# Finding five instead of three of 25 tiles of table rows by bf16 one-hot products

## What was changed

- The tiles that TensorE finds go from 3 to 5 of 25, and the gathers from 22 to 20.
- After the first layer, VectorE splits the table in SBUF into three bf16 parts whose sum is the f32 table, laid out feature by feature. The one-hots become bf16. In place of 7 f32 matmuls for each tile there are 21 bf16 ones, all added up in one PSUM bank.
- The products' outputs take five banks. To make room, the accumulator of the softmax (`acc`) is one tile in PSUM instead of two that alternate.
- The picked rows are laid out so that the sum over 14 reads neighbouring elements.
- The one-hots' activations have 640 columns instead of 384; a few scratch tiles move.

```diff
-PT = 3
+PT = 5
 GT1 = BT - PT
 PC = PT * P
 BC = BJ * TW
+SPLITS = 3
...
-        picked = [prod_f[:, picked_at + i * BC:picked_at + (i + 1) * BC].rearrange("p (a w) -> p a w", a=BJ)
+        picked = [prod_f[:, picked_at + i * BC:picked_at + (i + 1) * BC].rearrange("p (w a) -> p w a", a=BJ)
                   for i in range(2)]
...
-        acc_f = [tpw[i][:, 0:TW * BT] for i in range(2)]
-        acc = [a.rearrange("p (f t) -> p f t", t=BT) for a in acc_f]
+        acc_f = tpw[0][:, 0:TW * BT]
+        acc = acc_f.rearrange("p (f t) -> p f t", t=BT)
...
-        found = [bank(2), bank(5), hid[:, 0, :]]
+        found = [bank(2), bank(3), bank(4), bank(5), hid[:, 0, :]]
...
                     for g in range(NBATCH):
-                        mm = pe.matmul(found[i][:, 0:BC], hot[k][:, g, i * P:(i + 1) * P],
-                                       h1[:, g * BJ:(g + 1) * BJ, :].rearrange("p j w -> p (j w)"),
-                                       start=g == 0, stop=g == NBATCH - 1)
+                        for s in range(SPLITS):
+                            mm = pe.matmul(found[i][:, 0:BC], hot[k][:, g, i * P:(i + 1) * P], split(s, g),
+                                           start=g == 0 and s == 0, stop=g == NBATCH - 1 and s == SPLITS - 1)
                     mm.then_inc(found_ready, 1)
...
                 dve.sem_inc(h1_ready, 1)
+                whole = h1[:, js, :].rearrange("p j w -> p w j")
+                hi, mid, lo = (split(s, b).rearrange("p (w j) -> p w j", j=BJ) for s in range(SPLITS))
+                rest = picked[0]
+                link(dve.tensor_copy(hi, whole))
+                link(dve.tensor_tensor(rest, whole, hi, ALU.subtract))
+                link(dve.tensor_copy(mid, rest))
+                dve.tensor_tensor(lo, rest, mid, ALU.subtract).then_inc(splits_ready, 1)
...
-                    dve.tensor_tensor(picked[i % 2], found[i][:, 0:BC].rearrange("p (a w) -> p a w", a=BJ),
-                                      mask[:, k, i, :].unsqueeze(2).to_broadcast([P, BJ, TW]), ALU.mult).then_inc(found_used, 1)
+                    dve.tensor_tensor(picked[i % 2], found[i][:, 0:BC].rearrange("p (w a) -> p w a", a=BJ),
+                                      mask[:, k, i:i + 1, :].to_broadcast([P, TW, BJ]), ALU.mult).then_inc(found_used, 1)
...
-                    dve.tensor_reduce(ring[:, k, GT1 + i, :], picked[i % 2].rearrange("p a w -> p w a"), AX, ALU.add).then_inc(picked_ready, 1)
+                    dve.tensor_reduce(ring[:, k, GT1 + i, :], picked[i % 2], AX, ALU.add).then_inc(picked_ready, 1)
```

More of the change, by code:

```diff
@@ L52 @@
 BC = BJ * TW
+SPLITS = 3
 ROUND = 12582912.0
-assert NBATCH * BJ == NJ and BC <= 512 and PT <= 3
+assert NBATCH * BJ == NJ and BC <= 512 and PT <= 5
 TPAD = (ITERS + 1) * SLOTS * GT
@@ L111, in build, with split @@
         filled = big[:, 2 * T:3 * T]
+        split_lo = big[:, 3 * T:3 * T + NJ * TW // 2].bitcast(BF16)
         dstf = sb("dstf", [P, T])
         keep = sb("keep", [P, T])
-        xs_f = sb("xs", [P, max(NJ * D, FIRSTS)])
-        xs = xs_f[:, 0:NJ * D].rearrange("p (j d) -> p j d", d=D)
+        xs_f = sb("xs", [P, max(NJ * TW, FIRSTS)])
+        xs = xs_f[:, 0:NJ * TW].rearrange("p (j w) -> p j w", w=TW)[:, :, 0:D]
+        result = xs_f[:, 0:NJ * D].rearrange("p (j d) -> p j d", d=D)
+        split_hm = xs_f[:, 0:NJ * TW].bitcast(BF16)
+        def split(s, g):
+            if s == 2:
+                return split_lo[:, g * BC:(g + 1) * BC]
+            return split_hm[:, (2 * g + s) * BC:(2 * g + s + 1) * BC]
         idx = sb("idx", [P, SLOTS, GT], I32)
-        early = sb("early", [P, max(2 * SLOTS * HC + SLOTS * GT * XW, (4 + 2 * NBATCH) * PC)])
+        early = sb("early", [P, max(2 * SLOTS * HC + SLOTS * GT * XW, (4 + NBATCH) * PC)])
         rad = early[0:2 * NB, 0:SLOTS * HC].rearrange("p (k c) -> p k c", k=SLOTS)
         hid2 = early[:, SLOTS * HC:2 * SLOTS * HC].rearrange("p (b c) -> p b c", b=2)
-        rows = early[:, 2 * SLOTS * HC:2 * SLOTS * HC + SLOTS * GT * XW].rearrange("p (k t c) -> p k t c", k=SLOTS, t=GT)
+        rows_end = 2 * SLOTS * HC + SLOTS * GT * XW
+        rows = early[:, 2 * SLOTS * HC:rows_end].rearrange("p (k t c) -> p k t c", k=SLOTS, t=GT)
         near = [early[:, i * PC:(i + 1) * PC] for i in range(2)]
         qb = [early[:, (2 + i) * PC:(3 + i) * PC] for i in range(2)]
-        hot = [early[:, 4 * PC + i * NBATCH * PC:4 * PC + (i + 1) * NBATCH * PC].rearrange("p (g e) -> p g e", g=NBATCH)
-               for i in range(2)]
+        hot = [early[:, 4 * PC + i * (NBATCH * PC // 2):4 * PC + (i + 1) * (NBATCH * PC // 2)].bitcast(BF16)
+               .rearrange("p (g e) -> p g e", g=NBATCH) for i in range(2)]
         hid1 = sb("hid1", [P, HC])
@@ L143, in build @@
         state = sb("state", [P, D])
-        v_f = sb("v_f", [P, max(FIRSTS // 2, 3 * BJ * D, 2 * BLOCKS * PT + 3 * PC)])
+        v_f = sb("v_f", [P, max(FIRSTS // 2, 3 * BJ * D, 2 * PC)])
         v = [v_f[:, i * BJ * D:(i + 1) * BJ * D].rearrange("p (j d) -> p j d", d=D) for i in range(3)]
         amod = sb("amod", [P, BLOCKS * PT])
-        rounded = v_f[:, 0:BLOCKS * PT]
-        src_pe_i = v_f[:, BLOCKS * PT:2 * BLOCKS * PT]
-        row_at = 2 * BLOCKS * PT
+        assert rows_end + 2 * BLOCKS * PT + PC <= (4 + NBATCH) * PC
+        rounded = early[:, rows_end:rows_end + BLOCKS * PT]
+        src_pe_i = early[:, rows_end + BLOCKS * PT:rows_end + 2 * BLOCKS * PT]
+        row_at = 0
         row_i32 = v_f[0:BLOCKS + 2, row_at:row_at + PC]
         row_q = v_f[0:BLOCKS + 2, row_at + PC:row_at + 2 * PC]
-        rounded_row = v_f[0:BLOCKS + 2, row_at + 2 * PC:row_at + 3 * PC]
+        rounded_row = early[0:BLOCKS + 2, rows_end + 2 * BLOCKS * PT:rows_end + 2 * BLOCKS * PT + PC]
         mask = sb("mask", [P, 2, PT, BJ])
@@ L256, in build @@
         qb_in = [sem(f"qb_in{i}") for i in range(2)]
-        near_ready, hot_ready = sem("near_ready"), sem("hot_ready")
+        splits_ready, near_ready, hot_ready = sem("splits_ready"), sem("near_ready"), sem("hot_ready")
         found_ready, found_used = sem("found_ready"), sem("found_used")
@@ L524, in find_rows @@
                     for g in range(NBATCH):
-                        mm = pe.matmul(found[i][:, 0:BC], hot[k][:, g, i * P:(i + 1) * P],
-                                       h1[:, g * BJ:(g + 1) * BJ, :].rearrange("p j w -> p (j w)"),
-                                       start=g == 0, stop=g == NBATCH - 1)
+                        for s in range(SPLITS):
+                            mm = pe.matmul(found[i][:, 0:BC], hot[k][:, g, i * P:(i + 1) * P], split(s, g),
+                                           start=g == 0 and s == 0, stop=g == NBATCH - 1 and s == SPLITS - 1)
                     mm.then_inc(found_ready, 1)
-            pe.wait_ge(h1_ready, NBATCH)
+            pe.wait_ge(splits_ready, NBATCH)
             find_rows(0, 0)
@@ L651, in exponents @@
                 act.wait_ge(block_step, b * BLOCK_STEPS + 6)
-                act.activation(acc[k][:, D, :], diff[:, 1, :], ACT.Exp).then_inc(exp_ready, 1)
+                act.activation(acc[:, D, :], diff[:, 1, :], ACT.Exp).then_inc(exp_ready, 1)
                 act.activation(enter1[:, :], diff[:, 0, 0:1], ACT.Exp)
@@ L1049, in softmax_block @@
                 for f in range(0, D, MUL):
-                    ins = dve.tensor_tensor(acc[k][:, f:f + MUL, :].rearrange("p f t -> p t f"),
-                                            acc[k][:, D, :].unsqueeze(2).to_broadcast([P, BT, MUL]),
+                    ins = dve.tensor_tensor(acc[:, f:f + MUL, :].rearrange("p f t -> p t f"),
+                                            acc[:, D, :].unsqueeze(2).to_broadcast([P, BT, MUL]),
                                             ring[:, k, :, f:f + MUL], ALU.mult)
@@ L1056, in softmax_block @@
                 dve.wait_ge(decay_ready, b + 1)
-                first = acc[k][:, :, 0]
+                first = acc[:, :, 0]
                 dve.scalar_tensor_tensor(out=first, in0=got[1 - k][:, :, BT - 1], scalar=enter1[:, :], in1=first,
@@ L1062, in softmax_block @@
                     part = slice(f * BT, min(f + PART, TW) * BT)
-                    ins = dve.tensor_tensor_scan(got_f[k][:, part], decay_f[:, part], acc_f[k][:, part], 0.0,
+                    ins = dve.tensor_tensor_scan(got_f[k][:, part], decay_f[:, part], acc_f[:, part], 0.0,
                                                  ALU.mult, ALU.add)
@@ L1122, in _ @@
                 link(dve.tensor_tensor(vv[1], vv[0], h1[0:P, js, 0:D], ALU.add))
-                layernorm(xs[0:P, js, :]).then_inc(out_ready, 1)
+                layernorm(result[0:P, js, :]).then_inc(out_ready, 1)
                 dve.wait_ge(out_ready, b + 1)
```

## What the kernel has to compute

```python
s_src = h @ attn_w[:d]
s_dst = h @ attn_w[d:]
e = s_src[src] + s_dst[dst]
e = jnp.where(e >= 0, e, LEAKY_SLOPE * e)
m = jax.ops.segment_max(e, dst, num_segments=N)
ex = jnp.exp(e - m[dst])
denom = jax.ops.segment_sum(ex, dst, num_segments=N)
alpha = ex / denom[dst]
out = jax.ops.segment_sum(h[src] * alpha[:, None], dst, num_segments=N)
```

## The kernel as it stood

| | |
|---|---|
| time, median of 3 runs | 8091.43 us (8087.29 to 8095.44) |
| the profiled execution | 8086.3 us, span 8084.5 us |
| TensorE matmul busy | 5239.5 us (65%) |
| VectorE busy | 4828.7 us (60%) |
| ScalarE busy | 3062.7 us (38%) |
| GpSimd busy | 6069.4 us (75%) |
| chain that ended last | GpSimd 62%, issue 27%, DMA 5%, VectorE 3%, ScalarE 2% |
| granted TensorE clock, mean | 0.774 |

### Profiler output for the unedited kernel

The page is one execution under the profiler, slowest core; times in us unless marked ns, Lnnn a source line. Parts: engine busy times, 40 slices in busy tenths (PEclk is TensorE's granted clock), DMA queues, the critical chain, the costliest instruction groups (busy, mean ns, idle before and its releaser), DMA issues.

```text
span 8084.5 us, 63123 instructions
## 1 busy us (share of the span) xinstructions
PE 5239.5 (65%) x13796; PEld 2930.0 (36%) x13796; DVE 4828.7 (60%) x8100; ACT 3062.7 (38%) x4929; POOL 6069.4 (75%) x6281
## 2 busy tenths in 40 slices
PE   6676666766766766767661566766766666766660
PEld 3444444444444444444440233333333333333330
DVE  7888888888888888888872333333333333333332
ACT  3444444444444444333320243343343343343440
POOL 6777777777777777777767777777777777777776
PEclk7777777777777777777765787888888888888875
DMA  3111111111111111111110122222222222222221
GB/s 87 37 36 35 35 37 36 35 35 38 36 35 38 36 35 38 35 36 35 36 45 17 36 39 36 36 39 36 36 39 36 36 39 36 36 39 36 36 39 24
DMA packets 324610, 300.45 MB, mean 37 GB/s; under 512 B 169444, under 2 KB 285218, under 8 KB 323794
## 3 DMA queue, kind: packets, MB, share of 16 engines
q0 software_dynamic: 200800, 133.58, 13.1%
q1 hardware_dynamic: 123794, 166.71, 6.4%
HBM read 189.09 MB, written 110.73 MB: 37 GB/s over the span
## 4 chain that ended last, share of the span: by engine, by line
POOL 62%; issue 27%; DMA 5%; DVE 3%; ACT 2%; SPq 1%; POOLq 0%; DVEq 0%; PE 0%; ACTq 0%
POOL prod L383 32%; POOL early L383 26%; POOL msgs L383 2%; DMA idx<-in_src 2%; DMA early<-in_x_wide,idx 2%; ACT sums L598 1%; POOL starts L387 1%; DVE red L806 1%; POOL dst_row L383 1%; DVE red L804 1%; DVE msgs L842 0%; ACT hv L558 0%; SPq L317 0%; DVE prod L792 0%; DVE prod L787 0%
## 5 line engine op out<-in xcount | busy, mean ns | idle before, releaser
L383 POOL DMA_INDIRECT early<-in_x_wide,idx x3126 | 3065.1, 981 | 980.6 <-issue 954.9
L383 POOL DMA_INDIRECT prod<-table,idx x2750 | 2611.0, 949 | 838.5 <-issue 838.5
L525 PE MATMUL tpw<-sums,early 128*128 128x462 f32 x3500 | 1666.6, 641 | 1195.3 <-ACT early L678 1076.9
L482 PE MATMUL tpw<-w3s,early 128*128 128x256 f32 x6252 | 1844.1, 455 | 141.7 <-DVE prod L792 141.3
L482 PEld LDWEIGHTS tpw<-w3s,early 128*128 128x128 f32 x6252 | 1384.0, 229 | 733.4 <-DVE prod L792 279.1
L525 PEld LDWEIGHTS tpw<-sums,early 128*128 128x128 f32 x3500 | 769.8, 224 | 2090.9 <-issue 2081.0
L1027 DVE TENSOR_TENSOR score<-prod,big 128x25 f32<-128x25 f32 x125 | 24.8, 199 | 2159.1 <-DMA prod<-table,idx 2159.1
L475 PE MATMUL hid<-hid,w2s 128*128 128x384 f32 x1044 | 545.9, 610 | 1083.7 <-ACT hid L545 1082.4
L551 ACT ACTIVATE early<-hid,b2s 64x384 f32<-64x384 f32 x1044 | 599.0, 574 | 865.3 <-PE hid L471 858.4
L804 DVE TENSOR_REDUCE red<-prod 128x144 f32<-128x1152 f32 x521 | 702.3, 1348 | 17.6 <-DMA starts<-msgs 13.2
L652 ACT ACTIVATE tpw<-diff 128x25 f32<-128x25 f32 x125 | 24.4, 195 | 1809.9 <-DVE diff L1046 1809.9
(11 more groups left out here) (160 smaller groups left out, 4406.5 us busy)
## 6 DMA issues: line engine op xcount, KB each, us to landing
scan<-prod SPq DMA_DIRECT2D x125, 425.0 KB, 2.5
early<-in_x_wide,idx POOLq DMA_INDIRECT x3126
scan<-sums SPq DMA_DIRECT2D x130, 384.0 KB, 2.7
prod<-table,idx POOLq DMA_INDIRECT x2750, 2.4
early<-qrows SPq DMA_DIRECT2D x126, 192.0 KB, 4.0
early<-in_radial_t SPq DMA_DIRECT2D x262, 48.0 KB
big<-in_sh SPq DMA_DIRECT2D x1, 5904.0 KB, 30.6
idx<-in_src SPq DMA_DIRECT2D x262, 6.0 KB, 1.7
```

Of the source, the lines that this page charges most:

```text
L383: return pool.indirect_dma_start(out=dest, out_offset=None, in_=source, in_offset=bass.IndirectOffsetOnAxis(ap=index, axis=0))
L482: mm = pe.matmul(tpw_v(b)[:, t, :], hid2[:, b, at:at + P], w3s[:, :], start=True, stop=True)
L525: mm = pe.matmul(found[i][:, 0:BC], hot[k][:, g, i * P:(i + 1) * P], h1[:, g * BJ:(g + 1) * BJ, :].rearrange("p j w -> p (j w)"), start=g ...
```

## Forecast, written ahead of the run

The prediction took GpSimd's back-to-back gathers to bound the attention stage, with the other engines' added work fitting below 25.1 us a block. It summed 8091 - 313 (gathers removed) + 3 (splitting the table) = 7781 us, range 7765 to 7850.

## Timing with the edit

Faster: a run takes 3.6% less time than it did.

The changed kernel takes 7800.88 us (median of 4 runs, 7799.53 to 7802.29) against 8089.36 us for the kernel before on the same chip (4 runs). The ratio is 0.9644 with a 95% interval of 0.9632 to 0.9656: 288.5 us less.

A forecast was written before the change was run, and what follows sets the result against it.

The forecast's parts named there:

- two gathers of 1.254 us in each of 125 blocks: Attention stage: GpSimd's gathers alone set the pace; taking two from each block saves 313 us, new pace 25.1 us.
- half of an f32 pass: TensorE, attention stage: a bf16 product was expected to take 0.20 us; 105 fit if one takes under 0.239 us.
- 22.6 us of TensorE's work: TensorE per attention block: 21 us for 105 bf16 products plus 1.6 us of slower first passes, to fit into 25.1 us.
- 14.2 us allowed in proportion to the columns: ScalarE per attention block: 14 one-hot activations of 614 and 599 ns grow to 640 columns, at most 14.2 us.
- VectorE's five picks of a block: VectorE, attention stage: at most 5 x (977 + 640) ns, about 8 us.
- about 5 us of slack: Attention stage: the chain from a block's rows through one-hots, products and pick spans two blocks and keeps this slack.
- The strongest other way: TensorE, attention stage: bf16 product takes 0.40 us, 42 us per block, kernel some 9900 us; slower overall had 0.11.
- The step that was mis-sized: Outside the attention stage: splitting the table falls into a wait for the scatters; 3 us allowed.

## Afterwards

### Why the prediction was right, and where it was off

The measured 7800.88 us lie in the range of 7765 to 7850 us, 20 us above the 7781 us given.

**The main cause.** The attention stage runs at the pace of GpSimd's gathers, 1.25 us each, and the change takes two of 22 out of every block. A block went from 27.52 to 24.97 us, and 124 intervals of 2.55 us make the 316 us that the stage gained. With three tiles found and 22 gathers again, but everything else of the change kept, a block took 27.47 us and the kernel 8091 us: bf16, the new pick and the single accumulator bring nothing by themselves. With 21 gathers and f32 products a block took 26.27 us. The prediction forecast 313 us from two gathers of 1.254 us in each of 125 blocks. That was right within 1%, with a little luck: 248 gathers of 1.251 us are 310 us, and the other 6 us come from gathers of 1.249 us (24.97 / 20) in the profile after, where the profile before has 1.251 (27.52 / 22). That difference isn't the change's: with a third of the bf16 products left out it was 1.251 again (25.02 / 20).

**Whether TensorE's work fits.** The prediction took a bf16 product as half of an f32 pass (one of the two records of an f32 matmul), 0.20 us, from no row, and put 22.6 us of TensorE's work against a block of 25.1. The trace has 0.196 us at a granted clock of 1.00, 20.4 us from the first start to the last in a block without a pause, and in the mean 1744 busy us in 2000, or 21.8 us a block. The Trainium skill, TensorE: Matmul & The Clock Gate, section Back-to-back issue gap, gives N / 2.4 + 2.5 ns for an isolated warm matmul, which is an estimate of 195 ns for 462 columns, and about 131 ns at 512 columns for a stream of weight loads and matmuls. The trace has such a stream, and with 196 ns it agrees with the first figure and not with the second. That the products must fit was shown by the same five tiles in f32: 70 passes of 0.388 us are 27.16 us, a block took 27.12, TensorE is busy for 2000 of 2000 us, GpSimd waits 2.5 us a block, and the kernel took 8038.7 us. So bf16 is the condition for the fifth tile and not the source of the gain.

**ScalarE and VectorE.** ScalarE's 14 activations for a block's one-hots take 14 x 0.82 = 11.5 us, less than the 14.2 us allowed in proportion to the columns. From 384 to 640 columns the first kind went from 614 to 827 ns, 0.83 ns a column, so about 0.3 us of each doesn't grow. The prediction bounded VectorE's five picks of a block at 8 us. One multiplication is 0.64 us and one sum now 0.62, so five of each are 6.3 us. The prediction gave the chain from one block's rows through one-hots, products and pick about 5 us of slack. It shows as VectorE's wait for gathered rows before the score, 5.4 us in one block and 9.3 us in the next.

**The strongest other way.** The prediction's main rival was a bf16 product of 0.40 us, a whole f32 pass, which would have led to some 9900 us. Such products did come, but few: where TensorE had stood idle for 5.57 us, the first eight started 0.38 us apart ((6035.35 - 6032.29) / 8), at a granted clock of 0.57 from 6032 to 6036 us. Over 5200 to 7200 us the granted clock rose from 0.81 to 0.94, while TensorE's waits for one-hots fell from 640.9 to 252.8 us.

**The step that was mis-sized.** The sum allowed 3 us for everything outside the attention stage, and named only the splitting of the table. That work is hidden as forecast: from the last copy of the first stage to the first score the changed kernel needs 309.2 us, against 310.4. What was left out is the first stage. There the profiled run lost 33.7 us.

Of these, 12.4 us are gone before the first iteration ends: the loads of slot numbers for five tiles instead of three, 313 and 318 KB instead of 188 and 191, land 8 us later, the work on them takes another 1.2 us, and the refill of indices behind them is later by 3 us more. Kernels with four and five tiles found in f32 lost 5.7 and 12.5 us there, so it is the number of tiles, not bf16.

Another 5.7 us are lost at the load of the node features, which is written with a pitch of 33 words so that parts of the bf16 table can take its place batch by batch. It lands after 15.3 us instead of 9.3, and the last refill of indices and the load behind it wait in the same queue, while GpSimd stands idle for 9.5 us instead of 4.7. All three kernels with this pitch have the loss.

The remaining 15.6 us lie in the loop between, which took 4030 to 4056 us in six kernels that all have the same loop, and 9 us less in one that differed from the changed kernel only in the attention stage. They are longer gathers, 985 ns in the mean of the stage instead of 981, and not a wait; whether the change has a part in them stays open. The account closes: 316.3 - 33.7 + 1.2 + 0.2 (the end of the kernel) = 284.0 us, the difference of the two spans.

### What to carry to other kernels

Where one engine issues gathers back to back, price the change by the gathers that it takes away, and then ask of every other engine whether its larger share still fits below the new pace; a faster form of the work that replaces them is only worth having if the slower form doesn't fit. Here f32 would have done for one tile of the two. Look also at what the larger share needs before its stage: bigger tables to load and another pitch cost 18 us in a stage that the diff hardly names, because the loads at the start hold up the first iteration and the late load the last one.

### What the runs showed of the hardware

An f32 matmul of 462 columns takes two records of 0.388 us, 0.776 us, and a bf16 one 0.196 us, a quarter. The Trainium skill, FP8 and Floating Point Precision, section TensorE Precision Notes, speaks of four passes for true FP32; the trace agrees, with a factor of 3.96. (A pass in that sense is half of one record.) Three bf16 products in place of one f32 product are thus a quarter cheaper, 0.587 us, though each has a weight load before it: a bf16 load of 128 x 128 takes 0.10 us in the trace, and with products 0.196 us apart it lies wholly behind the product before it.

The windows view from 5200 to 7200 us (length; busy us of TensorE, its weight loads, VectorE, ScalarE, GpSimd; granted clock; DMA share; GB/s) for the kernel before, the changed one, and the changed one with three tiles:

```profile
5200.00:7200.00 2000.00, 1359.06 (x3041) 638.01 (x3040) 675.99 (x1809) 813.95 (x1348) 1512.66 (x1599) 0.81 0.21 37
```

```profile
5200.00:7200.00 2000.00, 1744.41 (x8416) 832.45 (x8415) 852.33 (x2321) 1136.60 (x1484) 1511.98 (x1602) 0.94 0.25 45
```

```profile
5200.00:7200.00 2000.00, 1065.24 (x4590) 482.06 (x4591) 598.16 (x1810) 811.70 (x1349) 1511.67 (x1603) 0.75 0.21 37
```

The granted clock was 0.81 with TensorE busy for 1359 us, 0.94 with 1744 us, and 0.75 with 1065 us. Where five f32 tiles made TensorE the bound, busy for all 2000 us, it was 1.00. GpSimd's work in these 2000 us didn't change with it: 1512 us in all three kernels above.
